# Running slice extremes by a maximum and a predicated copy on VectorE, and x's variance root ahead of the context halves

### What does this kernel compute?

```python
x = x + tanh(g_xattn) * attention(layernorm(x), ctx, mask)       # x1
xf = layernorm(x)                                                # 8192 tokens
tile_idx = argmax of sign scores (cluster first, then tile)      # one of 64
x_slice = xf_gamma_beta[:, 16 columns of tile_idx]
tok_min, tok_max = x_slice.min(axis=1), x_slice.max(axis=1)
onehot = tile_idx[None, :] == arange(64)[:, None]
tile_min = where(onehot, tok_min[None, :],  inf).min(axis=1)
tile_max = where(onehot, tok_max[None, :], -inf).max(axis=1)
u = clip((x_slice - tile_min[tile_idx]) / (tile_max - tile_min + 1e-8)[tile_idx], 0, 1 - 1e-6)
gi = int(u * 16); delta = (bases[gi] + slopes[gi] * frac) * output_scale
out = x + tanh(g_ffn) * (xf with delta in the 16 columns)
```

### What does the change do?

The running extremes move from GpSimd and lag 4 to VectorE and lag 3. GpSimd no longer builds the candidates (penalty, two products, two sums); VectorE takes, right after the slices, a maximum of the running extremes with the row's extremes and copies it under the one-hot mask. The maximum at the end of VectorE's step goes, and so does the last step of the pipeline, which held lag 4 alone. On GpSimd the root of x's variance comes ahead of the split of the context.

```diff
@@ -39,7 +39,7 @@
 P = 128
 BIG = 1e30
 EPS = 1e-5
-LAGS = range(-1, 5)
+LAGS = range(-1, 4)
 
 
 class Step:
@@ -193,7 +193,6 @@
         TK = sb("TK", [P, TT], F32)
         CAND = sb("CAND", [P, 2, R, NT], F32)
         RUN = sb("RUN", [P, 2, R, NT], F32)
-        PEN = sb("PEN", [P, R, NT], F32)
 
 
         ST1 = sb("ST1", [P, R, 2, 6], F32)
@@ -229,7 +228,7 @@
         XS = sb("XS", [P, R, DS], F32)
         E1 = sb("E1", [P, R, DS], F32)
         Y1 = sb("Y1", [P, R, DS], F32)
-        V = sb("V", [P, 2, 2, R], F32)
+        V = sb("V", [P, 2, R], F32)
 
 
         IDENT = sb("IDENT", [P, P], F32)
@@ -369,7 +368,6 @@
         y0_ready = sem("y0_ready")
         ctx_mean = sem("ctx_mean")
         slice_done = sem("slice_done")
-        cand_ready = sem("cand_ready")
         ran = sem("ran")
         coef_ready = sem("coef_ready")
         rec_ready = sem("rec_ready")
@@ -548,7 +546,7 @@
             for n, bit in enumerate((2048, 1024, 512, 4, 2, 1)):
                 nc.gpsimd.memset(BITS[:, n:n + 1], bit).then_inc(consts, 1)
 
-            chain = Chain(pool, p_chain, {0: 1, 2: 13, 3: 1, 4: 3}, NB, 0, p_apart, always_apart=True)
+            chain = Chain(pool, p_chain, {0: 1, 2: 13, 3: 1}, NB, 0, p_apart, always_apart=True)
 
             with pool.If(general_flag(pool)):
                 with pool.Fori(0, NB) as b:
@@ -637,25 +635,6 @@
                     nc.gpsimd.tensor_tensor(Y0S[:, bass.ds(R * b, R), :], Y1[:, :, :], wide(MEAN[:, k, :]),
                                             ALU.add).then_inc(y0s_done, 1)
 
-            def candidates(st):
-                if st.on(4):
-                    k = st.slot(4)
-                    wait_apart(pool, slice_done, st.batch(4) + 1, p_apart)
-                    if st.after(4, 1):
-                        wait_apart(pool, cand_ready, 2 * st.batch(4), p_apart)
-                    chain.link(nc.gpsimd.tensor_scalar(PEN[:, :, :], OH[:, k, :, 0, :], -1.0, BIG,
-                                                       ALU.add, ALU.mult))
-
-                    wait_apart(pool, ran, st.batch(4) + 1, p_apart)
-                    for w in range(2):
-                        chain.mark(nc.gpsimd.tensor_tensor(
-                            CAND[:, w, :, :], OH[:, k, :, 0, :],
-                            V[:, st.batch(4) % 2, w, :].unsqueeze(2).to_broadcast([P, R, NT]), ALU.mult))
-                    chain.wait()
-                    for w in range(2):
-                        nc.gpsimd.tensor_tensor(CAND[:, w, :, :], CAND[:, w, :, :], PEN[:, :, :],
-                                                ALU.add).then_inc(cand_ready, 1)
-
             def first_output(st):
                 if st.on(2):
                     k = st.slot(2)
@@ -692,10 +671,9 @@
                 coefficient(st)
                 centre_context(st)
                 y0_slices_of(st)
-                candidates(st)
                 first_output(st)
+                x_rstd(st)
                 split_context(st)
-                x_rstd(st)
                 chain.end(st)
 
             steps(pool, step)
@@ -1280,7 +1258,7 @@
             with dve.Else():
                 dve.wait_ge(flag_ready, 1)
 
-            chain = Chain(dve, v_chain, {0: 11, 1: 1, 3: 18}, NB, made[0], v_apart)
+            chain = Chain(dve, v_chain, {0: 11, 1: 1, 3: 19}, NB, made[0], v_apart)
 
             def softmax_bias(st):
                 if st.on(1):
@@ -1391,20 +1369,21 @@
                     chain.mark(nc.vector.tensor_tensor(XN[:, rows, :], E1[:, :, :], LOOK[:, :, DS:2 * DS], ALU.add))
                     chain.link(nc.vector.tensor_copy(TK[:, rows], LOOK[:, :, 2 * DS]), apart=True)
 
-                    if st.after(3, 2):
-                        wait_apart(dve, cand_ready, 2 * (b - 1), v_apart)
-                    chain.mark(nc.vector.tensor_reduce(V[:, b % 2, 0, :], XN[:, rows, :], AX_X, ALU.max))
-                    nc.vector.tensor_reduce(V[:, b % 2, 1, :], XN[:, rows, :], AX_X, ALU.min,
+                    chain.mark(nc.vector.tensor_reduce(V[:, 0, :], XN[:, rows, :], AX_X, ALU.max))
+                    nc.vector.tensor_reduce(V[:, 1, :], XN[:, rows, :], AX_X, ALU.min,
                                             negate=True).then_inc(slice_done, 1)
 
-            def take_candidates(st):
-                if st.on(4):
-                    dve.wait_ge(cand_ready, 2 * (st.batch(4) + 1))
-                    dve.wait_ge(ran, st.batch(4) + 1)
-                    nc.vector.tensor_tensor(RUN[:, :, :, :].rearrange("p w i t -> p (w i t)"),
-                                            RUN[:, :, :, :].rearrange("p w i t -> p (w i t)"),
-                                            CAND[:, :, :, :].rearrange("p w i t -> p (w i t)"),
-                                            ALU.max).then_inc(ran, 1)
+            def run_slices(st):
+
+
+                if st.on(3):
+                    b = st.batch(3)
+                    dve.wait_ge(slice_done, b + 1)
+                    dve.wait_ge(ran, b + 1)
+                    chain.link(nc.vector.tensor_tensor(CAND[:, :, :, :], RUN[:, :, :, :],
+                                                       V[:, :, :].unsqueeze(3).to_broadcast([P, 2, R, NT]), ALU.max))
+                    chosen = OH[:, st.slot(3), :, 0, :].bitcast(U16).unsqueeze(1).to_broadcast([P, 2, R, NT])
+                    nc.vector.copy_predicated(RUN[:, :, :, :], chosen, CAND[:, :, :, :]).then_inc(ran, 1)
 
             def step(st):
                 chain.begin(st)
@@ -1418,6 +1397,7 @@
                     last_row(st)
                 x_stats(st, 0)
                 slices(st)
+                run_slices(st)
                 add_readout(st, 0)
                 add_readout(st, 1)
                 x_stats(st, 1)
@@ -1428,7 +1408,6 @@
                 add_readout(st, 5)
                 x_stats(st, 3)
                 add_readout(st, 6)
-                take_candidates(st)
                 add_readout(st, 7)
                 if st.static and st.number() == 0:
                     constants()
```

### What did one profiled run look like?

The page is one execution under the profiler, slowest core; times in us unless marked ns, Lnnn a source line. Parts: engine busy times, 40 slices in busy tenths (PEclk is TensorE's granted clock), DMA queues, the critical chain, the costliest instruction groups (busy, mean ns, idle before and its releaser), DMA issues.

```text
span 597.3 us, 11004 instructions
## 1 busy us (share of the span) xinstructions
PE 463.5 (78%) x3576; PEld 372.3 (62%) x3576; DVE 456.9 (76%) x1071; ACT 358.4 (60%) x675; POOL 459.9 (77%) x617
## 2 busy tenths in 40 slices
PE   1999999999999989998989899999837732654400
PEld 1988788878778777887877778778625511221100
DVE  3339798979797978779797979797974575999990
ACT  1468779777877768686778777877635610223200
POOL 2244978898888989888888888888988483567784
PEclk9999999999999999899999999999957765789855
DMA  7741445261816253443436170712000000000082
GB/s 286 260 177 37 156 163 222 97 246 80 311 60 260 103 215 143 176 158 162 157 161 240 79 284 34 283 40 104 2 1 1 1 1 1 5 3 6 7 333 98
DMA packets 19387, 76.88 MB, mean 129 GB/s; under 512 B 6064, under 2 KB 7040, under 8 KB 17280
## 3 DMA queue, kind: packets, MB, share of 16 engines
q1 hardware_dynamic: 17376, 75.73, 33.1%
q0 software_dynamic: 1664, 0.43, 0.4%
q10 hardware_dynamic: 288, 0.00, 0.0%
HBM read 42.17 MB, written 33.98 MB: 127 GB/s over the span
## 4 chain that ended last, share of the span: by engine, by line
POOL 39%; PE 23%; DVE 16%; issue 16%; ACT 3%; DMA 1%; POOLq 1%; ACTq 0%; DVEq 0%
POOL X L675 7%; PE PS L967 7%; POOL CTXL L573 5%; PE PS L980 4%; DVE XH L1528 4%; PE PS L946 3%; POOL out_dram L709 3%; POOL CTXH L571 3%; POOL RR L591 3%; POOL CAND L656 2%; DVE XH L1519 2%; PE PS L1031 2%; POOL RX L682 2%; POOL CAND L651 2%; POOL XH L613 2%
## 5 line engine op out<-in xcount | busy, mean ns | idle before, releaser
L967 PE MATMUL PS<-CT,XT 128*128 128x128 f32 x1024 | 139.5, 283 | 1.7 <-ACT XT L746 1.7
L967 PEld LDWEIGHTS PS<-CT,XT 128*128 128x128 f32 x1024 | 127.2, 196 | 7.7 <-ACT XT L746 3.8
L746 ACT ACTIVATE SG<-PS,GB 128x512 f16<-128x512 f32 x128 | 99.2, 778 | 45.7 <-PE PS L980 44.6
L1325 DVE SCALAR_TENSOR_TENSOR X<-PS,COEF,X 128x512 f32<-128x512 f32 x128 | 93.1, 739 | 22.3 <-PE PS L1033 20.8
L1354 DVE COPY_PREDICATED XH<-KBITS,XH 128x1024 f32<-128x1024 int32 (+2 forms) x192 | 90.7, 544 | 3.5 <-DVE XH L1354 0.4
L980 PE MATMUL PS<-IDENT,XH 128*128 128x128 f32 x512 | 81.5, 285 | 11.0 <-issue 9.9
L709 POOL DMA_INDIRECT out_dram<-XH,IDX x52 | 61.7, 1186 | 31.7 <-DVE XH L1538 17.4
L1372 DVE BATCH_NORM_STATS2 ST<-X 128x6 f32<-128x512 f32 x128 | 81.7, 682 | 4.2 <-DMA X<-in_x_dram 4.2
L675 POOL TENSOR_SCALAR X<-X,YA,YC 128x1024 f32<-128x1024 f32 x64 | 80.4, 1273 | 4.8 <-POOL YC L665 4.8
L746 ACT ACTIVATE XT<-PS 128x512 f32<-128x512 f32 x128 | 74.1, 600 | 16.4 <-PE PS L946 14.7
L980 PEld LDWEIGHTS PS<-IDENT,XH 128*128 128x128 f32 x512 | 63.3, 146 | 29.0 <-issue 15.5
(11 more groups left out here) (167 smaller groups left out, 877.0 us busy)
## 6 DMA issues: line engine op xcount, KB each, us to landing
X<-in_x_dram SPq DMA_DIRECT2D x16, 2048.0 KB, 7.8
out_dram<-X SPq DMA_DIRECT2D x64, 512.0 KB, 3.0
CTX<-in_ctx_dram SPq DMA_DIRECT2D x16, 512.0 KB, 8.2
out_dram<-XH,IDX POOLq DMA_INDIRECT x52, 2.1
SLOPE<-L_ffn_spline_slopes_dram SPq DMA_DIRECT2D x1, 64.0 KB, 4.8
XN<-_L_ffn_spline_bases_dram SPq DMA_DIRECT2D x1, 64.0 KB, 2.2
XN<-L_ffn_spline_slopes_dram SPq DMA_DIRECT2D x1, 64.0 KB, 2.3
G<-in_g_xattn_dram ACTq DMA_DIRECT2D x1, 0.5 KB, 3.0
```

What stands on the lines that cost most here:

```text
L746: nc.scalar.activation(out, source, function, **more).then_inc(bank_free, 1)
L967: mm = nc.tensor.matmul(keys[:, i, :], XT[:, c % 4, i * P:(i + 1) * P], CT[:, c, :], start=False, stop=(c == NC - 1 and i == R - 1))
L1325: nc.vector.scalar_tensor_tensor(X[:, k, i, cols], OB[n % 2], COEF[:, i:i + 1], X[:, k, i, cols], ALU.mult, ALU.add, accum_out=OSUM[:, i, ...
```

### How long did it take before?

| what | value |
|---|---|
| time, median of 3 | 598.65 us (598.65 to 601.64) |
| the profiled execution | 599.09 us, span 597.3 us |
| granted TensorE clock, mean | 0.908 |
| busy: PE / DVE / ACT / POOL | 463.5 / 456.9 / 358.4 / 459.9 us |
| chain that ended last: POOL / PE / DVE / issue | 39% / 23% / 16% / 16% |

### What did the forecast say?

GpSimd, almost without a gap, was taken to set the pace in the steady steps. About +5 us over 14 steps (+0.4 each) and about 4 us back at the end gave 599.5 us, range 589 to 609.

### What happened to the run time?

New time over old: 0.996, so close to no change.

The changed kernel took 596.97 us at the median of 20 runs (595.16 to 599.11); the kernel before took 599.38 us beside it. The ratio is 0.996, with a 95% interval of 0.9947 to 0.9972: a gain of 0.4%, small and clear of the noise. The profiled span went from 597.3 to 596.6 us.

A forecast was written before the change was run, and what follows sets the result against it.

The forecast's parts named there:

- the freed time turns into a wait: On GpSimd in each step, the 3.44 us freed from the candidates become mostly a wait of about 2.5 us for x's variance.
- the variance comes later by 0.95 us: On VectorE per step: 1.8 us of new work, less 0.5 (last row sooner) and 0.35 (vanishing in waits for TensorE).
- the next statistics follow 0.45 us sooner: On GpSimd, root before split: statistics of x1 start at about 269.1 where they began at 269.5, 0.45 us gained.
- 14 steps are alike: Each of 14 steps grows by +0.5 us at most, +0.4 likely: about +5 us.
- the end gives back 4 us: At the end, two candidate rounds of 3.44 us leave the path to the merged extremes, 1.8 us enter: about 4 us.
- the strongest way to the other side: Pair hides in VectorE's waits, earlier predicated copies block GpSimd less: step 0.6 us shorter, 587 us; chance of faster 0.31.

### Why was the prediction wrong in direction, and nearly right in size?

The prediction gave 599.5 us, within 589 to 609, as a balance of a small loss per step and a small gain at the end. The time was 596.97 us: inside the range, but a gain of 0.4% that is clear of the noise, where a change of almost nothing towards slower was forecast.

That the number came out 2.5 us from the time is luck. The forecast was about 5 us lost over 14 like steps and 4 us won at the end. By the two traces, 10.7 us were lost by the third statistics of x1, which the forecast did not hold; the 13 steps behind them won 4.5 us in sum, where a loss was forecast; and the end won 7.1. The three misses are each larger than the outcome, and nearly cancel.

**The main cause of the outcome.** The change has two parts, and they work against each other. Moving the running extremes to VectorE is worth about 32 us: with that part alone (the root behind the split again) the kernel took 567.12 us, 0.9461 of the time before. Putting the root ahead of the split costs 20 us alone (619.58 us, 1.0325) and about 30 us on top of the move (567.12 against 596.97): 10 us of them by the third statistics of x1 (these start at 101.4 against 111.4 us), the rest mostly at 1.6 us a step (25.92 against 27.56). The 0.4% is what is left. The loss arises because GpSimd works in program order: it comes to the root before VectorE has the variance, waits (53.9 us in the run, where it waited 7.1 before), and the split, which needs nothing from that wait, stands behind it on the way to the next statistics of x1. The Trainium skill, "PSUM — Partial Sum Buffer", section "Engine vs sequencer instructions", says that ScalarE's, VectorE's and GpSimd's queues are strictly first in, first out. The trace agrees: the split starts 0.1 us after the root has ended, never during the wait.

**That the freed time turns into a wait: right.** The prediction expected GpSimd to wait about 2.5 us in a step for the variance, in place of the 3.44 us of candidates; the trace shows 2.65.

**That the variance comes later by 0.95 us: right in sum, wrong in its parts.** From the start of the statistics of x1 to the end of x's variance it was 21.5 us before and is 22.3 after. The prediction let VectorE, with an earlier softmax bias, take the last row of the norm half a microsecond sooner after its factors. So it did (0.04 us after the last factor, where it was 0.63), but the factors themselves came 0.64 us later, so that the row starts 8.05 us after the start of the statistics, where it was 8.00. Nor did the bias come much earlier: it had become a 1.90 us operation that ends with GpSimd's low context half, just as the statistics start. With the root behind the split the bias took 0.16 us. Nothing of the new work vanished in VectorE's waits for TensorE, for which 0.35 us were allowed (0.34 us before, 0.36 after). What came instead is that the slice operations ahead of the new maximum and predicated copy took about 1 us less.

The Trainium skill, "SBUF — State Buffer", section "Who interferes with whom", says that a VectorE instruction with two inputs in SBUF contends with a GpSimd instruction that reads SBUF. The bias has two such inputs, and the trace agrees: beside GpSimd's subtraction for the low half the bias took 1.90 us, without it 0.16.

**That the next statistics follow 0.45 us sooner: the term that failed in the step.** The prediction had GpSimd take the root when the variance is there, split then, and start the next statistics of x1. From the variance to these statistics it was 6.55 us before and is 5.26 after, a gain of 1.29 and not of 0.45. The split was priced at the 4.15 us between its start and the root in the old order, and the forecast start of the statistics leaves 4.73 us between the root and them; measured are 3.66, with the first half of the split at 1.05 us instead of 1.48 (it took 1.05 before too, in the steps that had no candidates yet). With this the step is 0.44 us shorter where 0.4 us longer was forecast, and the sign of the steps turns.

**That 14 steps are alike: wrong.** The first two steps between statistics of x1 had no candidates to lose, and the sum put nothing for them. They took 23.20 and 24.73 us before, with the root behind the split: the trace of before already held what a step costs without candidates in that order. In the changed kernel they take 27.77 and 27.50; with the candidates moved and the root behind the split they took 23.22 and 25.82, so it is the order that costs. In the changed kernel GpSimd waits 10.68 us for the variance ahead of the first statistics and 6.05 and 2.65 us in these two steps, each time with the split still to do. With the 3.4 us lost ahead of the first statistics the kernel is 10.7 us behind at the third statistics. The later steps give back 4.5 us in all (one of them took 29.86 us, at a granted clock of 0.94).

**That the end gives back 4 us: right in sign, too small.** From the last statistics of x1 to the finished extremes it took 40.1 us before and 33.0 after. The last slice alone needed 9.2 us from its first operation to the end of the last maximum, with two rounds of candidates in a row, and 2.6 with the pair. The forecast's own prices (two rounds of 3.44 us out, 1.8 us in) would have given 5.1.

**That the new maximum and predicated copy hide in VectorE's waits, named as the strongest way to the other side: not what happened.** With 15 of 16 tiles left out of the two operations the kernel took 580.52 us and the step 0.93 us less, for 1.0 us less of work. The steady step did become 0.44 us shorter, near the 0.6 us of that way, but behind the variance and not by hiding.

### What carries over to other kernels?

On an engine that works in program order, put the work that waits for nobody ahead of the operation that waits for another engine, however small and urgent that operation is: 1.4 us of root ahead of a split cost 30 us here. When a change frees time on the engine that sets the pace, look for the operation at which it will next stand, and see what lies behind it. Steps of the pipeline that lack the changed work, at its filling and its end, are measurements already lying in the trace of the kernel before.

### What did the runs show of the hardware?

With the root alone put ahead of the split, TensorE's clock fell in every other step. TensorE came to the transposes of the normed rows early and stood there, 34.8 us in 12 waits, up to 3.3 us. Some 1 us after the wait of 3.34 us its matmuls of 512 columns went from 0.48 to 0.78 us for about 6 us, and the mean granted clock of the step was 0.89, a mix of its levels of 1.2 and 2.4 GHz. In the next step the wait of 2.59 us was not followed by this, and the clock stayed at 1.00. The six steps with the lower clock took 29.5 to 31.0 us, the seven others behind the third statistics 21.9 to 28.3. The six are 13.5 us longer in sum than the same steps of the kernel before, and the seven are not longer; so what this run lost behind the third statistics lies in the steps with the lower clock. How much of it the clock itself costs, and how much the waits, was not measured apart.
